# A serial prologue reordered: split weight load, early statistics, softplus on another engine

## The edit

The weights of the first layer's attention part (1161 columns, 0.59 MB) come in a transfer of their own; the other 5632 columns, those of the feed-forward part, come behind the rest of x. VectorE takes the first statistics as soon as the first sequence is there, then prepares the weights, and clears padding after that. In the prologue, softplus and dt*u run on VectorE in place of GpSimd, which splits B and C meanwhile. TensorE's two matmuls that zero `p_y` move behind the first `prepare`. In the loop, for every sequence, `split_b` moves from place 38 to place 42 of GpSimd's order, behind dt_sum (40) and dt_times_u (41).

```diff
+W0_FIRST = W0_COLS["w1"][0]
...
-    SETUP_VEC = 12
+    SETUP_FIRST, SETUP_VEC = 5, 12
+    LATE_DMAS = 2
...
-    SETUP_DMAS = 3
+    SETUP_DMAS = 2
...
-        sp.dma_start(xr[:, FRONT * TJ:(FRONT + 1) * TJ, :], x_tiles[:, 0:TJ, :]).then_inc(loaded, 16)
+        sp.dma_start(xr[:, FRONT * TJ:(FRONT + 1) * TJ, :], x_tiles[:, 0:TJ, :]).then_inc(first_loaded, 16)
         sp.dma_start(setup_area[:, 0:S0_WIDTH], s0_in).then_inc(loaded, 16)
-        sp.dma_start(w[:, :], w0_in).then_inc(loaded, 16)
+        sp.dma_start(w[:, 0:W0_FIRST], w0_in[:, 0:W0_FIRST]).then_inc(loaded, 16)
         sp.dma_start(xr[:, (FRONT + 1) * TJ:(FRONT + NB) * TJ, :], x_tiles[:, TJ:, :]).then_inc(x_loaded, 16)
+        sp.dma_start(w[:, W0_FIRST:], w0_in[:, W0_FIRST:]).then_inc(x_loaded, 16)
...
         pe.wait_ge(loaded, 16 * SETUP_DMAS)
-        pe.wait_ge(setup_vec, SETUP_VEC)
-
-        nc.tensor.matmul(p_y[:, :], ident, hs[:, RH - 1, :], start=True, stop=True)
-        nc.tensor.matmul(p_y[P // 2:, :], ident[:, P // 2:], hs[:, RH - 1, :], start=True, stop=False)\
-            .then_inc(setup_pe, 1)
+        pe.wait_ge(setup_vec, SETUP_FIRST)
...
         for at in range(NT):
             prepare(0, 0, at)
+        pe.wait_ge(setup_vec, SETUP_VEC)
+        nc.tensor.matmul(p_y[:, :], ident, hs[:, RH - 1, :], start=True, stop=True)
+        nc.tensor.matmul(p_y[P // 2:, :], ident[:, P // 2:], hs[:, RH - 1, :], start=True, stop=False)\
+            .then_inc(setup_pe, 1)
         for j in range(2):
             spread_b(0, 0, j)
+        pe.wait_ge(x_loaded, 16 * LATE_DMAS)
...
+        def clear_padding():
+            for t in (xr[:, 0:FRONT * TJ, :], xr[:, TJ * (NB + FRONT):, :], u[:, 1, :, :], z[:, 1, :, :],
+                      fg[:, :, :], hs[:, RH - 2 * LAG:, :], fr[:, :, :]):
+                nc.vector.memset(t, 0.0).then_inc(setup_vec, 1)
+
+        def softplus_first():
+
+            dve.wait_ge(sp_exp.sem, sp_exp.at(0))
+            nc.vector.tensor_scalar(kept, ex, 1.0, 1.0, ALU.add, ALU.subtract).then_inc(sp_kept.sem, 1)
+            dve.wait_ge(sp_kept.sem, sp_kept.at(0))
+            dve.wait_ge(sp_ln.sem, sp_ln.at(0))
+            nc.vector.tensor_tensor(ex, ex, kept, ALU.subtract).then_inc(sp_rest.sem, 1)
+            softplus_mask(0, 0)
+            dve.wait_ge(sp_rest.sem, sp_rest.at(0, 1))
+            dve.wait_ge(dtp_read.sem, dtp_read.at(0))
+            nc.vector.tensor_tensor(dd[:, 0, :, :], dd[:, 0, :, :], ex, ALU.add).then_inc(sp_rest.sem, 1)
+            dve.wait_ge(sp_rest.sem, sp_rest.at(0))
+            dve.wait_ge(sp_mask.sem, sp_mask.at(0))
+            nc.vector.tensor_tensor(dd[:, 0, :, :], dd[:, 0, :, :], z[:, 0, :, :], ALU.add).then_inc(dt_done.sem, 1)
+            dve.wait_ge(dt_done.sem, dt_done.at(0))
+            dve.wait_ge(u_silu.sem, u_silu.at(0))
+            nc.vector.tensor_tensor(dd[:, 1, :, :], dd[:, 0, :, :], u[:, 0, :, :], ALU.mult).then_inc(du_done.sem, 1)
...
-        for at in range(NT):
-            prepare(0, 0, at)
-        dve.wait_ge(x_loaded, 16)
+        dve.wait_ge(first_loaded, 16)
+        a_stat(0)
+        make_weights()
+        clear_padding()
+        softplus_first()
+        dve.wait_ge(setup_vec, SETUP_VEC)
+        dve.wait_ge(setup_pe, 1)
+        dve.wait_ge(x_loaded, 16 * LATE_DMAS)
...
-        pool.wait_ge(setup_vec, SETUP_VEC)
-        pool.wait_ge(setup_pe, 1)
+        pool.wait_ge(loaded, 16 * SETUP_DMAS)
...
-            if at == 38:
+            if at == 42:
                 split_b(s, b)
...
-        for at in range(NT):
-            prepare(0, 0, at)
+        a_scales(0, 0)
+        split_b(0, 0)
+        pool.wait_ge(setup_vec, SETUP_VEC)
+        pool.wait_ge(setup_pe, 1)
```

More of the change, by code:

```diff
@@ L179, in layer0 @@
     x_loaded = sem("x_loaded")
+    first_loaded = sem("first_loaded")
     setup_act = sem("setup_act")
@@ L597, in _ @@
         nc.scalar.activation(a_neg[:, :], W("a_log"), ACT.Exp).then_inc(setup_act, 1)
-        act.wait_ge(setup_vec, SETUP_VEC)
+        act.wait_ge(first_loaded, 16)
+        act.wait_ge(setup_vec, SETUP_FIRST)
         def scale_rows(dst, src, scale, bias):
@@ L757, in _ @@
             decay(0, 0, j)
-        act.wait_ge(x_loaded, 16)
+        act.wait_ge(setup_vec, SETUP_VEC)
+        act.wait_ge(x_loaded, 16 * LATE_DMAS)
         with act.Fori(0, NB // 2) as m:
@@ L780, in _ @@
         prime(dve, "vector")
-        for t in (xr[:, 0:FRONT * TJ, :], xr[:, TJ * (NB + FRONT):, :], u[:, 1, :, :], z[:, 1, :, :],
-                  layer_out[:, 0, :, :], fg[:, :, :], hs[:, RH - 2 * LAG:, :], fr[:, :, :]):
-            nc.vector.memset(t, 0.0).then_inc(setup_vec, 1)
+        nc.vector.memset(layer_out[:, 0, :, :], 0.0).then_inc(setup_vec, 1)
         nc.vector.memset(dA[:, :, 0:1], 0.0)
         nc.vector.memset(rnT[:, 0:TAPS - 1], 0.0).then_inc(setup_vec, 1)
[L787 to L800, removed]
         def stats(s, at, src, done):
@@ L812, in stats, with make_weights @@
             last.then_inc(done.sem, 1)
+        def make_weights():
+            dve.wait_ge(loaded, 16 * SETUP_DMAS)
+            cw = S("conv_w", TAPS, DI)
+            for k in range(TAPS):
+                last = nc.vector.scalar_tensor_tensor(out=w_taps[:, k, :], in0=S("in_w")[:, 0:DI],
+                                                      scalar=W("norm_w"), in1=cw[:, k, :],
+                                                      op0=ALU.mult, op1=ALU.mult)
+            nc.vector.tensor_scalar(w_z[:, :], S("in_w")[:, DI:], W("norm_w"), None, ALU.mult)\
+                .then_inc(setup_vec, 1)
+            nc.vector.tensor_copy(pick_b[:, :, :], S("pick_b", NG0, P)).then_inc(setup_vec, 1)
+            dve.wait_ge(setup_act, 1)
+            nc.vector.tensor_scalar(a_neg[:, :], a_neg[:, :], -1.0, None, ALU.mult).then_inc(setup_vec, 1)
+        def clear_padding():
[18 more added lines that the diff above has]
+            nc.vector.tensor_tensor(dd[:, 1, :, :], dd[:, 0, :, :], u[:, 0, :, :], ALU.mult).then_inc(du_done.sem, 1)
         def read_half(s, b, hh):
```

## The computation

```python
xn = _rmsnorm(_layernorm(x), norm_w)
u, z = jnp.split(xn @ in_proj_w.T, 2, axis=-1)
u = silu(causal_depthwise_conv(u, conv_w) + conv_b)
dt, Bm, Cm = jnp.split(u @ x_proj_w.T, [8, 8 + 32], axis=-1)
dt = softplus(dt @ dt_proj_w.T + dt_proj_b)
h = exp(dt * A) * h + dt * Bm * u          # a scan over 512 steps, 256 channels x 32 states
y = (h * Cm).sum(-1) + u * D
out = (y * silu(z)) @ out_proj_w.T
```

## The kernel as it stood

| what | value |
|---|---|
| median of 3 runs (4303.23 to 4318.72) | 4318.41 us |
| the profiled execution: its time / its span | 4326.03 us / 4324.2 us |
| busy over the span: PE, DVE, ACT, POOL | 84%, 81%, 54%, 49% |
| mean granted clock of TensorE, share of full speed | 0.908 |
| 0 to 20 us: busy PE / DVE / ACT / POOL; DMA share | 2.00 / 13.72 / 1.54 / 0.29 us; 0.91 |
| 20 to 80 us: busy PE / DVE / ACT / POOL | 25.80 / 4.64 / 18.10 / 20.80 us |
| 200 to 400 us: busy PE / DVE / ACT / POOL | 168.00 / 181.87 / 121.46 / 152.11 us |

### Its profile

One profiled execution on the slowest core, in us unless ns is written; L12 is line 12 of the kernel. 1 busy time (PEld: TensorE's weight loads), 2 busy tenths in 40 slices (PEclk: granted clock), 3 DMA queues, 4 the chain that ended last, 5 costly groups with the idle time before them and its releaser, 6 DMA issues. The chain is left out here.

```text
span 4324.2 us, 52828 instructions
## 1 busy us (share of the span) xinstructions
PE 3649.6 (84%) x12614; PEld 1302.3 (30%) x12710; DVE 3497.0 (81%) x5399; ACT 2354.3 (54%) x3591; POOL 2100.7 (49%) x1358
## 2 busy tenths in 40 slices
PE   4878878788787887878875799999999969999999
PEld 1222222222122222222222233333333324444444
DVE  3999999999999999998971688888888856767766
ACT  3666566665666656666552266666666623333332
POOL 3887788877888778887771122222212210000000
PEclk7989989899898998989897599899899979999999
DMA  4111111111111111111111111111111100000000
GB/s 137 53 37 64 59 65 54 37 62 59 65 56 38 59 59 65 59 39 55 59 59 47 59 60 50 40 60 53 38 60 58 42 19 5 5 5 5 5 8 8
DMA packets 109163, 201.83 MB, mean 47 GB/s; under 512 B 12206, under 2 KB 35646, under 8 KB 108510
## 3 DMA queue, kind: packets, MB, share of 16 engines
q1 hardware_dynamic: 108894, 199.49, 14.1%
HBM read 161.22 MB, written 37.29 MB: 46 GB/s over the span
## 5 line engine op out<-in xcount | busy, mean ns | idle before, releaser
L1009 POOL TENSOR_TENSOR state<-state,c_rep 128x1024 f32<-128x1024 f32 x512 | 1203.2, 2359 | 384.0 <-DVE state L854 381.9
L854 DVE TENSOR_TENSOR_SCAN state<-decay,p_drive 128x1024 f32<-128x1024 f32 x512 | 1170.7, 2287 | 57.1 <-DVE p_drive L846 17.7
L1692 DVE TENSOR_REDUCE row_max<-p_scores 128x1 f32<-128x512 f32 x1088 | 686.6, 682 | 164.1 <-PE p_scores L1438 162.0
L1586 ACT ACTIVATE probs_T<-p_scores_T 128x512 f32<-128x512 f32 x1024 | 564.0, 597 | 347.5 <-PE p_scores_T L1456 342.8
L687 ACT ACTIVATE decay<-dt_rep,a_neg 128x511 f32<-128x511 f32 x1030 | 673.4, 711 | 99.2 <-DVE state L854 95.6
L846 DVE TENSOR_TENSOR p_drive<-dtu_rep,p_b 128x1024 f32<-128x1024 f32 x512 | 627.1, 1225 | 64.3 <-DMA dtu_rep<-dt_scratch 20.6
L450 PE MATMUL p_y<-state,w 128*32 128x512 f32 x2064 | 606.5, 670 | 30.2 <-DVE p_drive L846 15.9
L1438 PE MATMUL p_scores<-k_stack,q_stack 72*128 72x512 bf16 x1088 | 452.3, 428 | 32.9 <-DMA q_stack<-q_k_scratch 19.8
L1456 PE MATMUL p_scores_T<-q_stack,k_stack 75*128 75x512 bf16 x1024 | 414.2, 414 | 60.3 <-DMA q_stack<-minus_max_parts 48.3
L439 PE MATMUL p_b<-b_parts,pick_b 128*128 128x512 bf16 x418 | 176.5, 423 | 305.4 <-DVE p_drive L846 304.2
L706 ACT ACTIVATE ffn_raw<-p_ffn,w 128x512 f32<-128x512 f32 x208 | 142.3, 684 | 492.5 <-PE p_ffn L510 248.6
(11 more groups left out here) (231 smaller groups left out, 4888.3 us busy)
## 6 DMA issues: line engine op xcount, KB each, us to landing
c_rep<-c_scratch SPq DMA_DIRECT2D x136, 256.0 KB, 3.0
dt_rep<-dt_scratch SPq DMA_DIRECT2D x132, 256.0 KB, 3.2
dtu_rep<-dt_scratch SPq DMA_DIRECT2D x132, 256.0 KB, 3.0
k_stack<-q_k_scratch SPq DMA_DIRECT2D x216, 96.0 KB
q_stack<-q_k_scratch SPq DMA_DIRECT2D x216, 96.0 KB
dt_scratch<-dt_dtu SPq DMA_DIRECT2D x34, 512.0 KB, 3.4
q_k_scratch<-q_k_parts SPq DMA_DIRECT2D x36, 384.0 KB, 2.8
w<-w_in SPq DMA_DIRECT2D x1, 4456.0 KB, 13.9
```

Source lines behind the costliest of these rows:

```text
L854: nc.vector.tensor_tensor_scan(flat(pair(hs, j)), flat(pair(dA, j)), flat(p_dr[:, :, :]), 0.0, ALU.mult, ALU.add).then_inc(scanned.sem, 1)
L1009: nc.gpsimd.tensor_tensor(pair(hs, j), pair(hs, j), crep[:, j % NG0, :].unsqueeze(1).broadcast_to([P, 2, T]), ALU.mult)\
L1586: nc.scalar.activation(pt[:, i % RP, :], p_st[i % 2][:, :], ACT.Exp).then_inc(exped.sem, 1)
L1692: nc.vector.tensor_reduce(mx[:, j, h:h + 1], p_s[i % 3][:, :], AX.X, ALU.max).then_inc(maxed.sem, 1)
```

## On the chip

New time over old: 0.9966, so close to no change.

The changed kernel took 4302.7 us, median of 20 runs (4297.45 to 4315.89). The kernel before took 4316.14 us in 20 runs beside them (4303.23 to 4333.66). The ratio is 0.9966, 95% interval 0.9956 to 0.9976: about 14.7 us less (10.4 to 19.0), or 0.34%; the two medians themselves lie 13.4 apart.

A forecast was written before the change was run, and what follows sets the result against it. Ahead of the loop, one serial chain and not an engine was taken as the bound; savings in head and tail, with the rest unchanged, sum to about 21.5 us of 4318.41, giving 4297 us, 4284 to 4308 in 8 of 10 cases.

The forecast's parts named there:

- All that the chain loses, the time loses: Prologue: one serial chain up to the first drive at 84.62 us; all of it adds to the kernel's time.
- Head, "15 to 16 us less": Prologue up to the first norm: weights and GpSimd's scales start near 8 us, norm near 13 instead of 28.50.
- Tail, "5.5 to 7 us less": Prologue, end of exp to store of dt: 15.4 us falls to 8.5 to 10 with the chain on VectorE.
- The forecast's caution: Tail: VectorE's 1.23 us operations may stretch beside GpSimd's split of B; the mask beside busy GpSimd took 3.39.
- Store to first drive unchanged: Prologue, store of dt to first drive: the 12.6 us stay, the zeroing matmuls fitting beside them.
- The loop, "nothing": Loop: the later split of B delays stores, but they have slack; VectorE's only large wait is for TensorE; no change.
- The strongest way to slower: Loop: dt's replicas come late, VectorE waits some 3 us in 15 steps, 45 us, giving 4342 us; slower 0.03.

## Looking back

### Why the prediction was nearly right, and where it fell short

The prediction, 4297 us with 4284 to 4308, held the measured 4302.7 and gave 0.51 to a change within 0.5%, against 0.46 to a larger gain: near a coin toss. Its sum was 21.5 us saved; 14.7 were measured (10.4 to 19.0), and the first drive, the multiplication with which VectorE's loop begins, came 15.6 us earlier. That 4297 lies only 5.7 us off is in part luck: its base, 4318.41 from three runs, was 2.3 above the median of 20. The main cause of the gain: the prologue, a chain in which no engine is busy for long, lost 9.9 us ahead of its first norm and 5.45 us between softplus's exp and the store of dt, and VectorE's loop behind it could start that much sooner.

- **All that the chain loses, the time loses.** Right: 15.6 us at the first drive, 14.7 in the times. In five further kernels, each with one part of the change altered, the first drive came 8.1 to 19.0 us earlier than before, each time within the interval of the time saved. The two profiled spans differed by 24.9, but 2.9 of that lay in the loop and 6.4 behind the last drive, in work that the change leaves alone.
- **Head, "15 to 16 us less".** Wrong by some 5.6: 9.9. This is the term that was mis-sized, and the largest part of it was a wait that the prediction did not look for. The weights came at 8.59 us (forecast 8). The step that failed is that GpSimd's scales were taken to be the norm's last input. They were done at 14.24, and the norm started at 18.59, because SyncE hands out the semaphores' starting values behind its transfers and was held for 14.83 us at the new fifth one. With the starting values ahead of the two late transfers, and nothing else changed, the norm started at 14.66, the first drive at 65.67 instead of 69.02, and the kernel took 4296.03 us (ratio to before 0.9956, 0.9939 to 0.9973; the intervals overlap with the change's, so the trace and not the time is the proof). The rest of the shortfall, near 1.7 us, is the weights' 0.6 and slower scales: 5.4 us from the first's start to the last's end in place of 4.4. One step of them, a power on 128x4, took 1.96 against 1.04 before, at a time when VectorE prepared weights beside it.
- **What in the head paid.** Not mainly the split, on which the prediction's argument began. With the weights in one transfer again the norm started 6.0 us after they landed, against 13.3 before: 7.3 us come from taking VectorE's weight preparation, the zeroing matmuls and the statistics out of the stretch between the landing and the scales, where they had stood from 15.21 to 23.87 us. Padding was not on that stretch before, as its clearing ended near 15.3, just as the weights landed; the split needs it moved, for weights at 8.6 us would have met it, though no run shows the split without that. The split as made added 2.2 to 2.6 us, though it brought the weights 6.6 us earlier; 3.9 went to the held SyncE.
- **Tail, "5.5 to 7 us less".** Right, at the edge: 5.45. With softplus and dt*u back on GpSimd the stretch took 15.41 us, exactly as before, and the kernel 4308.5 us. By the rows the largest part, 3.45 us, is the split of B, which on GpSimd stood between the two additions and now runs beside VectorE's chain; VectorE's sooner operations give another 4.1, and the mask, now in the chain, takes 2.1 back. No run shows the split's part by itself. The forecast's caution was due: beside GpSimd's split of B the mask took 2.17 us and two additions 2.05 and 2.06, where the subtraction just ahead and dt*u just behind took 1.23.
- **Store to first drive unchanged.** Right: 12.59 against 12.57; the zeroing matmuls fitted beside it.
- **The loop, "nothing".** Right for the time. The strongest way to slower, replicas of dt that come late, did not happen: from 600 to 2200 us no engine waited for a transfer, and VectorE's one large wait, for TensorE, stayed at 33.2 us over 12 waits. From first to last drive the loop took 2151.3 to 2152.9 us in five traces with the late split, and 2154.2 and 2154.4 in two with the early one. Some 2 us may be the move's; where they arise is open, and the times do not resolve them.

### What to carry to other kernels

When a chain is shortened, ask of each operation on it for the wait that will end last afterwards, not only the one that ended last before: an engine that hands out starting values, or any other signal, behind its transfer issues is part of the chain as soon as an issue is held. Put such signals ahead of bulk transfers, and last of all the bulk transfer behind which an issue was held (here the one of many small pieces). In a serial stretch, first take out of the chain what the next operation doesn't read, onto an engine that is idle beside it, then move long operations to the engine that does them sooner.

### What the runs showed of the hardware

- **A transfer's issue can hold its engine.** Behind the rest of x, which goes in 512-byte pieces, 60 to a partition, the issue of the 2.88 MB rest of the weights took 14.37 to 16.90 us in four traces; ahead of x it took 0.43 us, and x behind it 0.90. It is thus not the number of transfers but the rest of x ahead. Whether its 7680 pieces or its 3.93 MB do it, and what runs full, was not measured.
- **VectorE and GpSimd stretch each other.** Where both worked on tiles in the on-chip memory at once, VectorE's additions went from 1.23 to 2.05 us and GpSimd's two steps of the split from 1.04 to 1.90 and from 1.15 to 2.01. The Trainium skill's page "SBUF — State Buffer", section "SBUF: two separate sides", calls the port pair that the two share "an exclusive lock, not a bandwidth split". The trace agrees that the two get in each other's way, by about 0.85 us an operation on either engine. It does not tell a lock from a split: neither engine lost as much as the other's whole operation takes alone (1.04 to 1.23 us).
- **One operation differs by far more than the others between the two engines.** Adding 1 and subtracting it again over 128x1024 float32 took 3.64 us on GpSimd and 0.69 on VectorE; an operation with two inputs took 2.34 and 1.23. The Trainium skill's page "GPSIMD Engine Reference", section "4.1 Engine selection", puts GpSimd at about twice the time for two inputs and near line rate for one. The first agrees (1.9 times). For this operation, which has one input but two steps of arithmetic, the measurement decides against it: 5.3 times, and longer than two inputs on GpSimd itself. A single step on one input of this size is in no row here.
- **The same load lands at different times.** The split weights landed at 8.59, 8.66, 8.72 and 10.53 us in four traces of the same transfers up to that point, and the single transfer at 15.21 and 16.88. A prologue's absolute times are thus good to about 2 us in one trace; stretches behind the landing compare better, though not all: from the first norm to the end of exp, the same work in all seven traces, it took 27.88 to 29.68 us.
